# Last chunk of item rows per group fetched by single-row transfers from SyncE and ScalarE

**Trace summary.** How to read it: one execution, slowest core, us unless ns; L and a number is a source line. 1 busy time by engine, 2 the same in 40 slices (tenths; PEclk the granted TensorE clock), 3 DMA queues, 4 the chain that set the end, 5 groups by cost and what they waited for, 6 DMA issues and landing times.

```text
span 2621.1 us, 45265 instructions
## 1 busy us (share of the span) xinstructions
PE 2432.6 (93%) x9923; PEld 1472.0 (56%) x9923; DVE 1997.7 (76%) x3355; ACT 1353.2 (52%) x2210; POOL 1948.9 (74%) x2053
## 2 busy tenths in 40 slices
PE   5799999999999999999999999999999999999997
PEld 3466655555555555555555555555555555555553
DVE  4488777777777777877877777778778777777787
ACT  2455555555555555555555555555555555555553
POOL 7777777777777777777777777777777777777772
PEclk9899999999999999999999999999999999999998
DMA  3222212222222222122222222222222222222210
GB/s 96 59 59 62 60 55 60 60 59 59 58 56 61 60 59 61 55 60 61 59 60 59 57 60 61 59 60 56 60 60 59 60 57 58 60 59 60 60 53 20
DMA packets 105388, 154.39 MB, mean 59 GB/s; under 512 B 57895, under 2 KB 67182, under 8 KB 105086
## 3 DMA queue, kind: packets, MB, share of 16 engines
q0 software_dynamic: 65568, 134.41, 18.7%
q1 hardware_dynamic: 39646, 18.43, 3.8%
HBM read 150.58 MB, written 2.10 MB: 58 GB/s over the span
## 4 chain that ended last, share of the span: by engine, by line
POOL 66%; issue 22%; PE 8%; SPq 2%; POOLq 1%; DVE 1%; DMA 1%; ACT 0%; DVEq 0%
POOL gathered L327 66%; SPq L254 1%; PE ps_a L673 1%; PE ps_l L640 1%; PE ps_l L579 1%; PE ps_a L579 1%; PE ps_t L622 1%; PE ps_bc L691 1%; POOLq L341 1%; PE ps_lg L655 0%; DMA rating_rows<-in_rating_emb 0%; PE ps_a L675 0%; PE ps_l L642 0%; DVE weighted L489 0%; SPq L249 0%
## 5 line engine op out<-in xcount | busy, mean ns | idle before, releaser
L327 POOL DMA_INDIRECT gathered<-in_item_emb,idx x2048 | 1947.6, 951 | 624.3 <-issue 623.4
L381 ACT ACTIVATE x_hi<-ps_l 128x512 fp32r<-128x512 f32 x512 | 305.3, 596 | 662.5 <-PE ps_l L642 662.5
L515 DVE SCALAR_TENSOR_TENSOR a_lo<-ps_a,a_hi 128x512 fp32r<-128x512 f32 x512 | 353.3, 690 | 308.0 <-ACT a_hi L389 306.3
L640 PE MATMUL ps_l<-e,w_f 128*128 128x512 f32 x1024 | 527.1, 597 | 0.8 <-DVE x_lo L500 0.8
L673 PE MATMUL ps_a<-x,wa_f 128*128 128x512 f32 x1024 | 522.2, 591 | 0.6 <-DVE a_lo L515 0.6
L500 DVE SCALAR_TENSOR_TENSOR x_lo<-ps_l,x_hi 128x512 fp32r<-128x512 f32 x512 | 352.6, 689 | 147.8 <-ACT x_hi L381 142.5
L484 DVE COPY e<-ps_t 128x512 f32<-128x512 f32 x512 | 351.9, 687 | 136.0 <-PE ps_t L622 129.9
L385 ACT ACTIVATE x<-ps_l,b_col 128x512 f32<-128x512 f32 x512 | 351.6, 687 | 196.8 <-PE ps_l L579 165.1
L622 PE MATMUL ps_t<-cst,gathered 128*128 128x128 f32 x2048 | 325.8, 282 | 129.5 <-DMA gathered<-in_item_emb,idx 123.4
L642 PE MATMUL ps_l<-onehot,rating_st 128*128 128x512 f32 x512 | 408.9, 799 | 0.0
L675 PE MATMUL ps_a<-ind,user_st 128*128 128x512 f32 x512 | 407.9, 797 | 0.0
(11 more groups left out here) (60 smaller groups left out, 2233.4 us busy)
## 6 DMA issues: line engine op xcount, KB each, us to landing
user_rows<-in_user_emb SPq DMA_DIRECT2D x3968, 0.5 KB
gathered<-in_item_emb,idx POOLq DMA_INDIRECT x2048, 2.5
rate_raw<-in_ratings SPq DMA_DIRECT2D x128, 80.0 KB
idx<-in_edge_idx SPq DMA_DIRECT2D x128, 8.0 KB
x<-in_node_of_edge SPq DMA_DIRECT2D x1, 2048.0 KB, 13.9
out_rows_dram<-out_rows SPq DMA_DIRECT2D x32, 64.0 KB
nidx_row<-in_node_idx SPq DMA_DIRECT2D x31, 0.5 KB
w_f<-in_w SPq DMA_DIRECT2D x1, 128.0 KB, 2.2
```

The source lines that it names most:

```text
L327: return nc.gpsimd.indirect_dma_start(out=dst, out_offset=None, in_=table, in_offset=bass.IndirectOffsetOnAxis(ap=index, axis=0))
L515: nc.vector.scalar_tensor_tensor(a1_lo[:, k, :], ps_a1[:], 0.0, a1_hi[:, k, :], ALU.max, ALU.subtract).then_inc(s_a1_lo, 1)
L640: nc.tensor.matmul(ps_l1[:], w1_f[:, 0, :], e[:, t % 2, :], start=True, stop=False)
```

**Timings so far.**

| what | value |
|---|---|
| time, median of 3 runs | 2622.31 us (2620.97 to 2622.91) |
| profiled execution, its own time | 2622.91 us |
| its span in the trace | 2621.1 us |
| PE busy | 2432.6 us (93%) |
| DVE busy | 1997.7 us (76%) |
| POOL busy | 1948.9 us (74%) |
| ACT busy | 1353.2 us (52%) |
| chain that ended last | POOL 66%, issue 22%, PE 8% |

**Reference program.**

```python
N, DEG, D = (4096, 64, 128)      # tables: 100000 users, 100000 items, 5 ratings, float32
e = item_emb[uv_adjacency]
r = rating_emb[ratings]
p = user_emb[nodes]
x = relu(concatenate([e, r], -1) @ w1 + b1)
x = relu(x @ w2 + b2)
pb = broadcast_to(p[:, None, :], x.shape)
a = relu(concatenate([x, pb], -1) @ wa1 + ba1)
a = relu(a @ wa2 + ba2)
logits = (a @ wa3 + ba3)[..., 0]
return einsum('nk,nkd->nd', softmax(logits, -1), x)
```

**Modification.** In groups 1 to 31 the last chunk of the last tile is no longer gathered by GpSimd. Its 128 rows go to a buffer of their own: 48 rows are fetched by single-row transfers from SyncE, 12 in each quarter of a group, and 80 by ScalarE, up to 6 in a round in rounds 1 to 14, placed between its activations. VectorE multiplies the row numbers, of items and of users, by 512 into byte offsets, and the single-row transfers address the tables as bytes. Registers are loaded 12 (items) or 32 (users) at a time, from places that are multiples of four words. The user rows of the first group get a buffer of their own, and SyncE's order of loads in a group is rewritten.

```diff
 LAG_SUM = 17
 LOGIT_DELAY = 2 * QT
 
-R_PT, R_PCOPY, R_PW, R_PX = 11, 11, 12, 13
-R_USER0, R_USER1 = 14, 4
-R_ONEHOT = 1
+R_PT, R_PCOPY, R_PW, R_PX = 12, 12, 13, 14
+R_USER0, R_USER1 = 15, 4
+R_ONEHOT = 2
 R_OUT = 1
 
 H_MAX, H_SUB, H_EXPSUM, H_NORM, H_ATTN = 4, 5, 6, 7, 0
 
 USER_ROWS = 32
-USERS = 100000
+USERS, ITEMS = 100000, 100000
+ROW_BYTES = 4 * D
+R_HALF0, R_HALF1, R_XOFF = 8, 13, 15
+
+X_TILE, X_CHUNK = GT - 1, CPT - 1
+X_PHASE = 12
+X_SP = GQ * X_PHASE
+X_AFTER = (2, 1, 1, 2)
+X_ROUND = sum(X_AFTER)
+X_ACT = P - X_SP
+X_ROUNDS_PER_LOAD = 2
+X_FIRST = 1
 
...
 GATHER_SLOTS = 8
@@ -144,9 +156,13 @@
         onehot = sb("onehot", [P, 2, TILE], F32R)
         idx = sb("idx", [P, GQ, QT * CPT], I32)
         nidx = sb("nidx", [P, 1], I32)
-        nidx_row = sb("nidx_row", [1, P], I32)
-
-        user_rows = sb("user_rows", [P, D])
+        gathered_x = sb("gathered_x", [P, D])
+        nidx_row, user_off = sb("nidx_row", [1, P], I32), sb("user_off", [1, P], I32)
+        xidx_row, x_off = sb("xidx_row", [1, P], I32), sb("x_off", [1, P], I32)
+        user_bytes = user_emb.bitcast(U8).rearrange("n d -> (n d)")
+        item_bytes = item_emb.bitcast(U8).rearrange("n d -> (n d)")
+
+        user_rows0, user_rows = sb("user_rows0", [P, D]), sb("user_rows", [P, D])
         user_T = sb("user_T", [P, GT, 2, NPT])
         user_x = sb("user_x", [P, 2, D])
...
         s_a1, s_a2, s_bc = sem("s_a1"), sem("s_a2"), sem("s_bc")
@@ -217,6 +235,18 @@
         def softmax_live(g, r):
             return not isinstance(g, int) or 0 < softmaxes(g, r) <= TILES // HT
 
+        def has_x(g):
+
+            return not isinstance(g, int) or 0 < g < GROUPS
+
+        def load_offsets(engine, offsets, table_rows):
+            return nc.values_load_multi_w_load_instructions(
+                offsets, [engine], min_val=0, max_val=ROW_BYTES * (table_rows - 1),
+                skip_runtime_bounds_check_because="row numbers of the table, times a row's bytes")[1]
+
+        def row_at(table_bytes, offset):
+            return table_bytes[bass.ds(offset, ROW_BYTES)].rearrange("(a d) -> a d", a=1)
+
         def groups(eng, group, last_rounds):
             for g in range(FIRST):
                 group(g, GT)
@@ -244,18 +274,29 @@
                 sp.dma_start(nidx_row[:], node_idx[g].rearrange("p a -> a p")
                              ).then_inc(s_nidx_row, 16)
 
+            def load_xidx(g):
+                col = X_TILE % QT * CPT + X_CHUNK
+                with nc.allow_non_contiguous_dma(reason="row numbers of one chunk"):
+                    sp.dma_start(xidx_row[:], edge_idx[g, X_TILE // QT, :, col:col + 1]
+                                 .rearrange("p a -> a p")).then_inc(s_xidx_row, 16)
+
             def load_users(part):
                 at = USER_ROWS * part
-                picked = nc.values_load_multi_w_load_instructions(
-                    nidx_row[0:1, at:at + USER_ROWS], [mybir.EngineType.SP], min_val=0,
-                    max_val=USERS - 1,
-                    skip_runtime_bounds_check_because="node indices name rows of the table")[1]
-                for k, user in enumerate(picked):
-                    sp.dma_start(user_rows[at + k:at + k + 1, :], user_emb[bass.ds(user, 1), :]
-                                 ).then_inc(s_user[part], 16)
+                offsets = load_offsets(mybir.EngineType.SP, user_off[0:1, at:at + USER_ROWS], USERS)
+                for k, offset in enumerate(offsets):
+                    sp.dma_start(user_rows[at + k:at + k + 1, :].bitcast(U8),
+                                 row_at(user_bytes, offset)).then_inc(s_user[part], 16)
+
+            def load_items(part):
+                at = X_PHASE * part
+                offsets = load_offsets(mybir.EngineType.SP, x_off[0:1, at:at + X_PHASE], ITEMS)
+                for k, offset in enumerate(offsets):
+                    sp.dma_start(gathered_x[at + k:at + k + 1, :].bitcast(U8),
+                                 row_at(item_bytes, offset)).then_inc(s_x_sp, 16)
 
             sp.dma_start(nidx[:], node_idx[0]).then_inc(s_nidx, 16)
             sp.dma_start(idx[:, 0, :], edge_idx[0, 0]).then_inc(s_idx[0], 16)
+            load_nidx(1)
             for dst, src in (
...
+            def count(register, by, g):
+                if not isinstance(g, int):
+                    sp.reg_add(register, register, by)
 
             def group(g, _):
                 more = group_live(g, 0) and group_live(g, -1)
                 users_more = group_live(g, 0) and group_live(g, -2)
-                for q in range(GQ):
-                    if more:
-                        sp.wait_ge(s_t, done(g, QT * q + QT - 1, 0))
-                        load_idx(g + 1, q)
-                    if q == 0 and group_live(g, 2):
-                        sp.wait_ge(s_out_c, g - 1)
-                        sp.dma_start(out[g - 2], out_rows[:]).then_inc(s_out, 16)
-                    if q == 2 and more:
-                        wait_counted(s_ut, staged, g, isinstance(g, int) and g + 2)
-                        if users_more:
-                            wait_counted(s_nidx_row, listed, g, isinstance(g, int) and (g + 2) * 16)
-                        wait_counted(s_onehot, encoded, g, isinstance(g, int) and g * GQ + GQ)
-                        load_ratings(g + 1)
-                    if q >= 2 and users_more:
-                        load_users(q - 2)
-                    if q < 2 and more:
-                        load_users(q + 2)
-                    if q == 1 and users_more:
-                        load_nidx(g + 2)
-                if not isinstance(g, int):
-                    sp.reg_add(staged, staged, 1)
-                    sp.reg_add(listed, listed, 16)
-                    sp.reg_add(encoded, encoded, GQ)
+                if more:
+                    sp.wait_ge(s_t, done(g, QT - 1, 0))
+                    wait_counted(s_user_off, halves, g, lambda g: 2 * (g + 1))
+                    load_idx(g + 1, 0)
+                if group_live(g, 2):
+                    sp.wait_ge(s_out_c, g - 1)
+                    sp.dma_start(out[g - 2], out_rows[:]).then_inc(s_out, 16)
+                if users_more:
+                    load_nidx(g + 2)
+                    count(halves, 1, g)
+                if more:
+                    if not (isinstance(g, int) and g == 0):
+                        wait_counted(s_x_off, listed, g, lambda g: g)
+                    load_xidx(g + 1)
+                    count(listed, 1, g)
+                    load_users(2)
+                if has_x(g):
+                    load_items(1)
+
+                if more:
+                    sp.wait_ge(s_t, done(g, 2 * QT - 1, 0))
+                    load_idx(g + 1, 1)
+                    load_users(3)
+                if has_x(g):
+                    load_items(2)
+
+                if more:
+                    sp.wait_ge(s_t, done(g, 3 * QT - 1, 0))
+                    wait_counted(s_onehot, encoded, g, lambda g: g * GQ + GQ)
+                    load_idx(g + 1, 2)
+                    load_ratings(g + 1)
+                    count(encoded, GQ, g)
+                if has_x(g):
+                    load_items(3)
+
+                if users_more:
+                    sp.wait_ge(s_nidx, 16)
+                    wait_counted(s_ut, staged, g, lambda g: g + 2)
+                    wait_counted(s_user_off, halves, g, lambda g: 2 * (g + 2) - 1)
+                    load_users(0)
+                    count(staged, 1, g)
+                    count(halves, 1, g)
+
+                if more:
+                    sp.wait_ge(s_t, done(g, 4 * QT - 1, 0))
+                    load_idx(g + 1, 3)
+                if users_more:
+                    load_users(1)
+                if more:
+                    sp.wait_ge(s_nidx, 16)
+                    wait_counted(s_x_off, listed, g, lambda g: g + 1)
+                    load_items(0)
...
                     for c in range(CPT):
+                        if has_x(g) and (r, c) == (X_TILE, X_CHUNK):
+                            continue
                         col = (r % QT) * CPT + c
                         gather(gathered[:, slot, c, :], item_emb,
                                idx[:, r // QT, col:col + 1]).then_inc(s_gather[slot], 16)
...
+            def load_item_offsets(r):
+                at = X_SP + X_ROUND * (r - X_FIRST)
+                size = min(X_ROUND * X_ROUNDS_PER_LOAD, P - at)
+                return at, load_offsets(mybir.EngineType.Activation, x_off[0:1, at:at + size], ITEMS)
+
+            def load_items(part, r, stage):
+                at, offsets = part
+                first = X_SP + X_ROUND * (r - X_FIRST) + sum(X_AFTER[:stage])
+                for row in range(first, min(first + X_AFTER[stage], P)):
+                    act.dma_start(gathered_x[row:row + 1, :].bitcast(U8),
+                                  row_at(item_bytes, offsets[row - at])).then_inc(s_x_act, 16)
+
             def group(g, rounds):
```

(91 more changed lines are left out.)

**Predicted.** GpSimd's gathers were taken to bound the kernel at 80 us a group; one fewer in 31 groups saves 38.7 us, with SyncE (66) and ScalarE (70) under 78.7. Forecast 2587 us, range 2581 to 2640.

**After the run.** Change in run time: +0.24%.

The changed kernel took 2628.64 us (median of 13 runs, 2625.1 to 2630.83) against 2622.17 us before (13 runs): a ratio of 1.0024, with a 95% interval from 1.0015 to 1.0032. The forecast was 2587 us. The gain did not come; the kernel is a little slower.

A forecast was written before the change was run, and what follows sets the result against it.

The forecast's parts named there:

- the 78.7 us of GpSimd's 63 gathers: GpSimd's time per group after losing one gather, the limit other engines had to stay under for the gain to come.
- SyncE's sum: SyncE's work per group: 176 × 0.27 + about 13 us of loads + 5 us of other issues = 66 us.
- 176 rows of 0.27 us: SyncE's single-row transfers per group, each estimated as 228 ns plus some 40 ns of gap, without register instructions.
- 13 us of register loads: SyncE's register loads per group, about 13 us; those ahead of 32 rows had taken about 2.3 us before.
- 5 us of other issues: SyncE's issues per group other than single rows and register loads, put at 5 us.
- The forecast of ScalarE: ScalarE's group: 42 us + 80 × 0.27 + 6 us of loads = 70 us, little to spare in rounds carrying rows.
- 31 × 1.25 = 38.7 us: GpSimd's saving over the kernel: one gather of 1.25 us fewer in each of 31 groups.
- The warning: Strongest way to end slower: SyncE's register instructions stay and its group grows to 91.6 us; slower had a chance of 0.24.
- The slower way named: On SyncE, a row remains at 0.418 us: 176 × 0.418 + 18 = 91.6 us per group, 2985 us in all.

**Why the prediction was wrong.**

- **The main cause: SyncE became the limit.** In the changed kernel its work for one group adds up to 80.95 us with no wait inside the loop, and a group takes 81.07 us, against 80.19 us before. The forecast had 66 us for it, with room to spare under the 78.7 us of GpSimd's 63 gathers, and so expected 2587 us, a gain. With 16 of its 48 item rows handed to ScalarE the whole work took 2592.04 us; with 16 more put on SyncE it took 2792.54 us, in one run; without its item rows 2592.64 us. That last run kept ScalarE's rows and VectorE's new operations, so neither of these is the main cause.
- **The step that failed is the size of SyncE's sum, in two of its terms.** The forecast added 176 rows of 0.27 us, 13 us of register loads and 5 us of other issues. The 0.27 us rested on the expectation that byte offsets make all register instructions needless. One kind went, another stayed: a 29 ns MOVE ahead of each transfer, and the gaps around it. The 176 rows took 57.7 us, 0.328 us each, where 47.5 were forecast: 10.2 us too few. "Other issues" were put at 5 us and measured 9.5, of which 2.9 are the gap at the turn of SyncE's loop; the register loads were right (13.8). Against the row of before (13.39 us for 32, 0.418 each) the byte offsets do save some 90 ns a row.
- **The term that nobody had counted decides the sign.** SyncE runs its groups in a loop, and each time the loop turns round it stalls for 2.41 us or more, waiting for nothing that the profile shows. SyncE overran GpSimd by less than that (81.07 us a group against 79.24): with its groups written out, and nothing else changed, the kernel took 2592.02 us (ratio to the kernel before 0.9892) and a group 79.24 us. An estimate from the measured parts: without the stall alone the sum would be some 78.5 us, without the error in the row alone 70.8, and both are under GpSimd's pace, so it took both to lose the gain. In the kernel before SyncE had 9.7 us of waits for TensorE in each group, which took up such stalls. That was the mistake of method: the queue was judged by the sum of its transfers, not by the spacing from group to group less its waits. In the trace of before that is 80.19 less 9.7, 70.5 us, where the forecast's own terms (128 rows of 0.418 us, four loads of 2.3 and 5 of other issues) make 67.7; the difference of 2.8 us is about the stall, and the gap of 3.76 us with only 0.4 of waiting shows where it lies.
- **What the stall consists of is shown in part.** It goes with the packets of the DMA queue that the profile calls "instruction": without SyncE's item rows a turn of the loop is 306 instructions, the stall 0.20 to 0.24 us, and this queue carries 31 packets in the whole kernel; in the changed kernel the turn is 406 instructions, the stall 2.41 to 2.88 us, and the packets are 191. That SyncE waits for these packets is not shown. The Trainium skill's page "Advanced Engine Details and Errata", section Control Flow Timing, gives about 108 ns for a compare-and-branch. The trace has 48 to 59 ns for SyncE's own, so by either figure the 2.41 us are not the branch alone.
- **The forecast of ScalarE was too cautious.** It was put at 70 us by adding 80 rows of 0.27 us to its activations. The transfers run beside the activations, as this stretch of the changed kernel's timeline shows (an activation, then two transfers that start 0.06 us into it):

```profile
1313.37 0.60 ACT L472 ACTIVATE x_hi<-ps_l 128x512 fp32r<-128x512 f32 x1 [0.68 <-PE ps_l L780]
1313.43 0.52 ACTq L458 DMA_DIRECT2D gathered_x<-in_item_emb  x2
```

  With ScalarE's rows left out altogether the kernel still took 2620.15 us (ratio to the kernel before 1.0004, against 1.0024 with them); with 96 instead of 80 on it, 2592.04.
- **The removed gathers were worth less than 31 × 1.25 = 38.7 us.** Where GpSimd binds again a group went from 80.19 to about 79.24 us, 0.95 instead of 1.25, and the kernel won 28 us. Part of the rest is seen: a gather took 953 to 954 ns on average instead of 951 (2017 of them, some 4 to 6 us), and with SyncE's loop written out GpSimd waited 8.5 us for TensorE to free its ring, where it had waited 0.9.
- **The warning was aimed at the right engine.** The slower way named was that the register instructions stay and SyncE needs 91.6 us a group, 2985 us in all. Half of it happened: one register instruction stayed, the row fell to 0.328 us and not to 0.27, and the group came to 80.95 us between the 66 hoped for and the 91.6 feared. That the measured 2628.64 us lies inside the stated range of 2581 to 2640 us is owed to the width of the range: no way named in the forecast led to a small loss, and the slower way that was named lay far outside it.

**What to carry to other kernels.**

Before work is moved to a queue that "only" issues transfers, its serial time per period is to be measured as the spacing from period to period less its waits; that holds the register loads, the small instructions around each transfer and the turn of the loop, which a sum of transfers leaves out. A loop on such a queue can be written out, or its turn kept short: here a turn of 306 instructions had almost no stall, one of 374 had the whole of it. When two engines share such work, the split is a size to be tried: here 16 rows of 128 decided between 2592 and 2629 us (ratios to the kernel before 0.9895 and 1.0024). ScalarE could issue transfers beside its activations almost for nothing, while SyncE, which does nothing else, was full.

**What the runs showed of the hardware.**

- The turn of SyncE's loop stalled it for 2.38 to 3.07 us in the five kernels whose turn has 374 to 438 SyncE instructions, and for 0.20 to 0.24 us in the one with 306, where the profile's "instruction" queue carried 31 packets instead of 159 to 191; in written-out groups the next transfer followed the last row of a group within some 0.1 us (a block of 12 rows ended at 194.53, the index load started at 194.65).
- Taking away a register instruction of 37 ns in front of each transfer saved about 90 ns a row: 0.418 us with it, 0.328 without.
- SyncE's register loads took 2.05 to 2.26 us for 32 words and about 1.04 us for 12.
- After a stand of 4.93 us TensorE had 0.50 of its clock (1.2 GHz) for 2.6 us and 0.54 on average for 2 more, before it was back at 1.00 (2.4 GHz). Over the kernel the granted clock was 0.972 (0.993 before), and 0.988 with SyncE's loop written out.
- The row of a transfer in the profile is short beside the time until its data can be used: 228 ns on SyncE, but TensorE started 3.1 us after the last one had been issued. The Trainium skill's page "Perfetto Trace Analysis", section DMA Instruction — HWDGE, says the movement of the data is not in the profiled span, and the trace agrees by those 3.1 us.
